# A vision layer on eight cores: another order of the background work in the slots of the middle images

## The chip, the cores and the metric

The kernel runs on the 8 cores of one Trainium2 chip. Each core has its own run of 4 of the 32 images, all weights, and no traffic with the others. The metric is the device time of the slowest core in microseconds, as the median of several runs.

## The reference, cut to what matters

```python
h = tok(x)                                   # gray, two Scharr filters, |.|, mean: 256 x 256 per image
h = h + attn(layernorm(h))
h = h + ffn(layernorm(h))                    # relu(h w1 + b1) w2 + b2

# attn: 16 heads of 64, 256 tokens and 4 memory keys
q, k = l2norm(x @ Wq), l2norm(cat(mem_k, x @ Wk))
dots = 10 * q k^T                            # per head
dots = einsum('hg,bgij->bhij', W_pre_th, dots)
dots = where(causal, mask, dots)
dots = where(dots < 64th largest of the row, mask, dots)
attn = einsum('hg,bgij->bhij', W_post_th, softmax(dots))
out  = (attn @ v) * head_scale * sigmoid(x @ Wg + bg)
return out @ Wo
```

## The kernel before

Everything is float32, and the orders of all engines are written by hand: each engine walks the same schedule in its own program, and semaphores join them.

The 16 heads of 8 query rows make one block of 128 partitions (16 heads x 8 rows), so that the mixing over heads is one product with a 128 x 128 matrix. Two blocks are one slot; an image has 16 slots. In a middle image slots with even numbers take large blocks (queries of the second tile of 128 tokens, `dots1`), odd ones small blocks (`dots0`).

A slot s, in the engines' functions `core` and the step `softmax`:

- SyncE (`regroup`) loads the rows of slot s+4 from `dots0` or `dots1` into one of two buffers `by_row`, once the buffer is free and, for the first slot of a tile, once `dots_ready` says that the tile is written.
- GpSimd adds the causal mask to the scores of slot s+2 (`mask_future`, L634) and multiplies the rows of slot s+3 with the inverse lengths of the keys (`scale_rows`, L647, from `k_rows`).
- TensorE makes the post products of slot s-1 (`post_products`, L810), then the scores of slot s+2 (`score_products`, L795).
- ScalarE copies the probabilities of slot s-1 (`copy_probs`, L1216) and the scores of slot s+2 (`copy_scores`, L1170); at the step `softmax` it scales the mixing matrix of slot s by VectorE's reciprocal (`normalise_mix`, L1202) and takes the exponentials of slot s+1 (`exponentials`, L1193).
- VectorE takes the maximum of slot s+1 (`find_max`, L1476 or L1478), cuts and sums the probabilities of slot s (`cut_and_sum`, L1529), gives the reciprocal of slot s (`give_inverse`, L1539), and then searches the 64th largest value of slot s+1 (`find_cut`, L1507 and L1513), in up to 7 rounds of two instructions for each of the two blocks.

Around these the schedule puts background steps. `SCHEDULE`, which only the middle images 1 and 2 use, says for each slot which steps stand before and behind the softmax. Image 0 has `FIRST_SCHEDULE`, image 3 `LAST_SCHEDULE`. Each engine runs its part of every step in the order of the tuple, behind its `core` of that slot. "prev", "cur" and "next" say whose image the step serves: while image i is in its softmax, image i-1 gets its projection and feed-forward part and image i+1 its edges, norm, q, k and dots.

The steps that the change touches:

- `q` and `k`, units 0 to 3: eight matmul instructions on TensorE (`features`, L862), then two passes of ScalarE, a copy (L1391) and a square (L1392). The squares of q stand in `wide`, which ffn_up uses later.
- `sum_q`, `sum_k`: TensorE sums the squares (L873) after all four units have been copied (`copied`), ScalarE copies the result (L1395). `turn_q`, `turn_k`: TensorE transposes it (L883), ScalarE copies it to `root_q` or `root_k` (L1400).
- `root_q`, `root_k`: GpSimd takes the power -1/2 (L619, L620), one tile of tokens after the other, and for k spreads the result (L625). After the second tile of k it gives `k_root_ready`.
- `k_rows`: TensorE waits for `k_root_ready` (L1088 and following), transposes (L1093), ScalarE copies into `k_rows` (L1324) once GpSimd has scaled the last rows of the current image.
- `dots1`, 16 heads, and `dots0`, 8 units of two heads: TensorE (L898), ScalarE copies with the factor `root_q` (L1308, L1318). The last gives `dots_ready`.
- `xn2_t`, `ffn_up` units 0 to 3 (TensorE L862, ScalarE L1380 into `wide`), `ffn_down` 0 and 1 (TensorE L1024; unit 0 takes the bank and waits until all four units of ffn_up have been copied), `add_output` (VectorE L1687). `add_b2` is GpSimd's (L721).
- `norm2`: VectorE's moments stand in `add_project`, GpSimd (L611 to L615) prepares, ScalarE normalises (L1235).

Four PSUM banks rotate over the background steps in the order of the schedule (`rotate`); `take_bank` waits until the step four places before has been copied. Every engine is in order, so a step that waits holds all that stands behind it on its engine.

Of the kernel before, what the change touches and what calls it, by code (L numbers as in the profile page):

```python
# [66 lines left out]
    5: (("cur", "softmax"),),  # L67
    6: (("prev", "project"), ("cur", "softmax")),
    7: (("cur", "softmax"), ("next", "q", 0, 1)),
    8: (("prev", "add_project"), ("next", "q", 1, 3), ("cur", "softmax"), ("prev", "norm2"), ("next", "q", 3, 4)),  # L70
    9: (("cur", "softmax"), ("next", "k", 0, 1), ("next", "sum_q")),
    10: (("next", "turn_q"), ("next", "root_q", 1, 2), ("next", "root_q", 0, 1), ("cur", "softmax"), ("next", "k", 1, 4)),
    11: (("cur", "softmax"), ("next", "sum_k"), ("prev", "xn2_t"), ("next", "turn_k"), ("next", "root_k", 0, 1)),
    12: (("cur", "softmax"), ("prev", "add_b2"), ("prev", "ffn_up", 0, 1), ("next", "dots1", 0, 8),
        ("next", "root_k", 1, 2), ("next", "dots1", 8, 16)),
    13: (("cur", "softmax"), ("next", "k_rows"), ("next", "dots0", 0, 4), ("prev", "ffn_up", 1, 2),
        ("next", "dots0", 4, 8)),
    14: (("cur", "softmax"), ("prev", "ffn_up", 2, 4)),
    15: (("prev", "ffn_down", 0, 2), ("cur", "softmax"), ("prev", "add_output")),
}  # L80

LAST_SCHEDULE = {
# [44 lines left out]
def vit_layer(nc, x, scharr, Wq, Wk, Wv, W_pre, W_post, mem_k, mem_v, head_scale, Wg, bg, Wo, w1, b1, w2, b2, out):  # L127
# [10 lines left out]
    NP = NB // 2  # L138
# [49 lines left out]
    with ExitStack() as ctx:  # L188
        def sb(name, shape):
            return ctx.enter_context(nc.sbuf_tensor(name, shape, F32))  # L190

        def sem(name):
            return ctx.enter_context(nc.semaphore(name))
# [28 lines left out]
        xn2_t = sb("xn2_t", [P, KT, N])  # L222
# [7 lines left out]
        dots0 = sb("dots0", [P, H, J0])  # L230
        dots1 = sb("dots1", [P, H, J])
# [15 lines left out]
        root_q = sb("root_q", [P, TT, H])  # L247
        root_k = sb("root_k", [P, TT, H])
        k_rows = sb("k_rows", [P, N])
# [93 lines left out]
        by_row_here = [sem(f"by_row_here{i}") for i in range(2)]  # L343
# [763 lines left out]
        def _(act):  # L1107
# [3 lines left out]
            def full(u):  # L1111

                act.wait_ge(pe_act[BANK[u]], tally(pe_act[BANK[u]]))
                return bank(u)


            def both(ins, u, ready):
                ins.then_inc(act_step, 1)

                act.wait_ge(act_step, tally(act_step))  # L1120
                act.sem_inc(bank_free[BANK[u]], 1)
                act.sem_inc(ready, 1)

            def free(ins, u):
                ins.then_inc(bank_free[BANK[u]], 1)
# [112 lines left out]
            def background(step, i, lo=0, hi=1):  # L1238
# [62 lines left out]
                if step == "dots1" and lo == 0 and i == 0:  # L1301

                    act.wait_ge(by_row_here[1], 16 * NP)
                if step == "dots1":
                    for h in range(lo, hi):
                        u = f"first_dots1.{h}" if i is None else f"dots1.{h}"
                        ps = full(u)
                        ins = act.mul(dots1[:, h, :], ps[:, 0:J], root_q[:, 1, h:h + 1])  # L1308
                        both(ins, u, dots_ready) if h == H - 1 else free(ins, u)
# [86 lines left out]
                if step in ("turn_q", "turn_k"):  # L1396
# [5 lines left out]
                    both(ins, step, sums_ready)  # L1402

            run(prologue, background, core, lambda: copy_probs(NP - 1, LAST_ORDER))

            act.wait_ge(out_stored, tally(out_stored, 16 * (1 + TT)))
# [323 lines left out]
```

## Time and profile before

| | us |
|---|---|
| median of 3 runs | 545.34 |
| lowest and highest run | 545.32, 546.99 |
| profiled execution, time | 544.36 |
| its span on the slowest core | 542.6 |
| spans of the eight cores | 538.3 to 542.6 |
| busy: TensorE matmul, VectorE, ScalarE, GpSimd | 460.2, 445.4, 292.8, 181.5 |

The profiled core is core 2; cores 0 and 6 have the same span within 0.1 us. Times in the rows are from the start of its span. A TensorE group counts as busy from its first instruction to the modelled end of its last, so a busy TensorE isn't one at its peak. Square brackets at the end of a row give the idle time of that engine in front of the group and what ended it. The first image ends its slots at about 187, the middle images lie between 187 and 417, the last one behind.

### The profile page before, as it was taken

What the parts mean: (1) busy time and instruction counts of PE and PEld (TensorE: products, weight loads), DVE (VectorE), ACT (ScalarE), POOL (GpSimd) and SP (SyncE); (2) the same over time, 40 slices, a digit from 0 to 9 for tenths busy, and PEclk for the clock granted to TensorE, in tenths of its full rate; (3) what the DMA queues carried; (4) which work ended last, traced back from release to release, by engine and by line L of the source; (5) the groups of instructions that cost most, each with busy time, mean ns of one, the idle gap of its engine ahead of it and who ended that gap; (6) DMA issues with size and microseconds to landing.
All of it is one profiled execution on the core that took longest, in us unless ns stands there. A gap on an engine that the chain in (4) does not pass through costs nothing. (4 is left out here: it accounts for less than half of the span.)

```text
span 542.6 us, 9988 instructions; the slowest of 8 cores (538.3 to 542.6 us)
## 1 busy us (share of the span) xinstructions
PE 460.2 (85%) x2604; PEld 337.8 (62%) x2604; DVE 445.4 (82%) x2284; ACT 292.8 (54%) x947; POOL 181.5 (33%) x359
## 2 busy tenths in 40 slices
PE   6865887979877999899789998989799698679997
PEld 5654653558555546776567656856577456357796
DVE  4427814989997999899999799999989999899932
ACT  3342783656656345757785366576872455635311
POOL 6352332520644243225821333128511211331001
PEclk9995977998966699999999999999789899779899
DMA  6941014201001211111011411111012100310000
GB/s 200 274 154 30 7 15 104 33 6 21 12 7 21 48 53 23 27 30 20 12 21 24 102 19 20 27 23 22 13 26 43 18 15 15 50 20 1 1 21 21
DMA packets 26441, 21.70 MB, mean 40 GB/s; under 512 B 9540, under 2 KB 25092, under 8 KB 26384
## 3 DMA queue, kind: packets, MB, share of 16 engines
q1 hardware_dynamic: 22280, 15.69, 14.9%
q10 hardware_dynamic: 4104, 5.37, 3.0%
q8 instruction: 21, 0.34, 0.2%
q14 instruction: 36, 0.29, 0.2%
HBM read 10.83 MB, written 1.05 MB: 22 GB/s over the span
## 5 line engine op out<-in xcount | busy, mean ns | idle before, releaser
L1513 DVE MAX8 cut<-work 128x8 f32<-128x132 f32 (+20 forms) x588 | 171.3, 331 | 0.4
L1507 DVE MATCH_REPLACE8 work<-cut,work 128x132 f32<-128x132 f32 (+20 forms) x492 | 158.9, 329 | 0.0
L634 POOL TENSOR_TENSOR scores<-scores,future 128x8 f32<-128x8 f32 x128 | 24.7, 214 | 208.5 <-ACTq L1178 206.7
L810 PE MATMUL pt_ps<-mix_n,probs 128*128 128x128 f32 (+15 forms) x400 | 72.4, 307 | 23.4 <-ACT mix_n L1202 23.2
L810 PEld LDWEIGHTS pt_ps<-mix_n,probs 128*128 128x128 f32 (+15 forms) x400 | 48.6, 167 | 53.3 <-ACT mix_n L1202 34.6
L1202 ACT ACTIVATE mix_n<-post_mix,inv_total 128x128 f32<-128x128 f32 x128 | 44.3, 394 | 47.0 <-DVE inv_total L1539 38.3
L1216 ACT COPY pt<-pt_ps 128x128 f32<-128x128 f32 (+16 forms) x196 | 40.8, 264 | 42.8 <-PE pt_ps L810 40.2
L795 PE MATMUL score_ps<-by_row,pre_mix 128*128 128x232 f32 (+16 forms) x136 | 52.3, 476 | 11.4 <-POOL by_row L647 11.1
L647 POOL TENSOR_TENSOR by_row<-by_row,k_rows 128x512 f32<-128x512 f32 (+13 forms) x64 | 50.1, 782 | 29.1 <-DMA by_row<-dots 29.1
L898 PE MATMUL bank<-k_t,q_t 64*128 64x132 f32 (+1 forms) x256 | 45.8, 449 | 11.3 <-ACT wide L1380 4.9
L898 PEld LDWEIGHTS bank<-k_t,q_t 64*128 64x128 f32 x256 | 35.5, 241 | 20.6 <-ACT wide L1380 5.7
L1193 ACT ACTIVATE probs<-scores,neg_max 128x132 f32<-128x132 f32 (+27 forms) x128 | 46.3, 398 | 1.4 <-ACT scores L1170 0.3
L1529 DVE SCALAR_TENSOR_TENSOR probs<-scores,cut,probs 128x260 f32<-128x260 f32 (+24 forms) x100 | 37.7, 412 | 7.2 <-ACT probs L1193 6.4
L1170 ACT ACTIVATE scores<-score_ps 128x136 f32<-128x136 f32 (+16 forms) x68 | 26.2, 393 | 27.8 <-PE score_ps L795 27.2
L1507 DVE MATCH_VALUE_LOAD work<-cut,work 128x8 f32 x492 | 37.0, 75 | 0.4
L795 PEld LDWEIGHTS score_ps<-by_row,pre_mix 128*128 128x128 f32 x136 | 23.9, 216 | 21.1 <-POOL by_row L647 15.4
L862 PE MATMUL bank<-xn_t,wg_sb 128*128 128x256 f32 x128 | 32.1, 406 | 0.0
L1476 DVE MAX8 top<-scores 128x8 f32<-128x124 f32 (+8 forms) x72 | 21.8, 344 | 12.0 <-POOL scores L634 11.7
L977 PE MATMUL bank<-wv_sb,xn_t 128*128 128x512 f32 x64 | 31.6, 635 | 0.0
L862 PEld LDWEIGHTS bank<-xn_t,wg_sb 128*128 128x128 f32 x128 | 26.3, 207 | 6.2 <-issue 2.6
L862 PE MATMUL bank<-xn_t,wq_sb 128*128 128x256 f32 x96 | 24.0, 404 | 5.5 <-ACT xn_t L1385 2.9
L1308 ACT ACTIVATE dots<-bank,root_q 128x260 f32<-128x260 f32 x64 | 26.1, 477 | 3.4 <-PE bank L898 1.8
(190 smaller groups left out, 804.5 us busy)
## 6 DMA issues: line engine op xcount, KB each, us to landing
x_in<-in_x_dram ACTq DMA_DIRECT2D x3, 768.0 KB, 7.3
w_sb<-in_L_ffn_w_dram SPq DMA_DIRECT2D x2, 1024.0 KB, 14.9
by_row<-dots SPq DMA_DIRECT2D x8, 130.0 KB
wq_sb<-in_L_attn_Wq_dram ACTq DMA_DIRECT2D x1, 1024.0 KB, 12.2
wk_sb<-in_L_attn_Wk_dram ACTq DMA_DIRECT2D x1, 1024.0 KB, 14.6
wv_sb<-in_L_attn_Wv_dram SPq DMA_DIRECT2D x1, 1024.0 KB, 10.5
wo_sb<-in_L_attn_Wo_dram SPq DMA_DIRECT2D x1, 1024.0 KB, 13.5
wg_sb<-in_L_attn_Wg_dram SPq DMA_DIRECT2D x1, 1024.0 KB, 15.8
```

What stands on the lines that cost most here:

```text
L647: ins = pool.tensor_tensor(keys, keys, k_rows[:, 0:n - MEM].unsqueeze(1).to_broadcast([P, 2, n - MEM]), ALU.mult)
L795: mm = pe.matmul(score_ps[r][:, at:at + len(ks) * n], pre_mix[:], by_row[:, r, ks[0]:ks[-1] + 1, 0:n], start=True, stop=True)
L810: last_mm = pe.matmul(pt_ps[k][0:j1 - j0, P * t:P * t + P], probs[:, s % 2, k, j0:j1], mix_n[:, s % 2, k, :], start=True, stop=True)
L862: mm = pe.matmul(ps[:, N * e:N * e + N], w[:, c, P * f:P * f + P], src[:, c], start=(c == 0), stop=(c == KT - 1))
L898: mm = pe.matmul(ps[:, n * at:n * at + n], q_t[rows, h // 2, P * t:P * t + P], k_t[rows, h // 2, 0:n], start=True, stop=True)
L977: mm = pe.matmul(ps[:], xn_t[:, c, P * jt:P * jt + P], wv_sb[:, c, 512 * half:512 * half + 512], start=(c == 0), stop=(c == KT - 1))
L1193: act.activation(probs[:, s % 2, k, 0:n], scores[:, s % 4, k, 0:n], ACT.Exp, bias=neg_max[:, s % 2, k:k + 1], scale=-1.0 if negated(order[ ...
L1202: act.mul(mix_n[:, s % 2, k, :], post_mix[:], inv_total[:, s % 2, k:k + 1]).then_inc(mix_ready, 1)
L1216: ins = act.copy(dst, src)
L1507: dve.match_replace(wrk[k], cut8[:, s % 2, k, :], src[k] if r == 1 else wrk[k], TAKEN).then_inc(block_step[k], 1)
L1513: dve.max(cut8[:, s % 2, k, :], wrk[k]).then_inc(block_step[k], 1)
L1529: dve.scalar_tensor_tensor(out=pr, in0=scores[:, s % 4, k, 0:n], scalar=cut8[:, s % 2, k, at:at + 1], in1=pr, op0=ALU.is_ge if kind == "to ...
```

## The change

Only the slots 8 to 15 of `SCHEDULE` get another order, and ScalarE gets one wait. In the new order

- q units 2 and 3 stand a place later (unit 3 in slot 9, where k unit 0 was), and k units 0 to 2 stand in slot 10, unit 3 in slot 11;
- in slot 11 `xn2_t` stands ahead, and k unit 3 and the first four heads of `dots1` stand in front of `sum_k`, `turn_k` and the first root of k;
- in slot 12 eight heads of `dots1` stand in front of ffn_up unit 0, four behind the second root, and `k_rows` stands at the end of slot 12, not in slot 13 behind the softmax;
- in slot 13 two units of `dots0` stand in front of the softmax, and ffn_up unit 2 is added; unit 3 and the first half of ffn_down stand in slot 14, the other half in slot 15;
- ScalarE waits, before it writes `dots1`, until the row loads of the even slots of this image have landed.

```diff
-    8: (("prev", "add_project"), ("next", "q", 1, 3), ("cur", "softmax"), ("prev", "norm2"), ("next", "q", 3, 4)),
-    9: (("cur", "softmax"), ("next", "k", 0, 1), ("next", "sum_q")),
-    10: (("next", "turn_q"), ("next", "root_q", 1, 2), ("next", "root_q", 0, 1), ("cur", "softmax"), ("next", "k", 1, 4)),
-    11: (("cur", "softmax"), ("next", "sum_k"), ("prev", "xn2_t"), ("next", "turn_k"), ("next", "root_k", 0, 1)),
-    12: (("cur", "softmax"), ("prev", "add_b2"), ("prev", "ffn_up", 0, 1), ("next", "dots1", 0, 8),
-        ("next", "root_k", 1, 2), ("next", "dots1", 8, 16)),
-    13: (("cur", "softmax"), ("next", "k_rows"), ("next", "dots0", 0, 4), ("prev", "ffn_up", 1, 2),
-        ("next", "dots0", 4, 8)),
-    14: (("cur", "softmax"), ("prev", "ffn_up", 2, 4)),
-    15: (("prev", "ffn_down", 0, 2), ("cur", "softmax"), ("prev", "add_output")),
+    8: (("prev", "add_project"), ("next", "q", 1, 2), ("cur", "softmax"), ("prev", "norm2"), ("next", "q", 2, 3)),
+    9: (("cur", "softmax"), ("next", "q", 3, 4), ("next", "sum_q")),
+    10: (("next", "turn_q"), ("next", "root_q", 1, 2), ("next", "root_q", 0, 1), ("cur", "softmax"), ("next", "k", 0, 3)),
+    11: (("cur", "softmax"), ("prev", "xn2_t"), ("next", "k", 3, 4), ("next", "dots1", 0, 4), ("next", "sum_k"),
+         ("next", "turn_k"), ("next", "root_k", 0, 1)),
+    12: (("cur", "softmax"), ("prev", "add_b2"), ("next", "dots1", 4, 12), ("prev", "ffn_up", 0, 1),
+         ("next", "root_k", 1, 2), ("next", "dots1", 12, 16), ("next", "k_rows")),
+    13: (("next", "dots0", 0, 2), ("cur", "softmax"), ("next", "dots0", 2, 4), ("prev", "ffn_up", 1, 2),
+         ("next", "dots0", 4, 8), ("prev", "ffn_up", 2, 3)),
+    14: (("cur", "softmax"), ("prev", "ffn_up", 3, 4), ("prev", "ffn_down", 0, 1)),
+    15: (("prev", "ffn_down", 1, 2), ("cur", "softmax"), ("prev", "add_output")),
...
+                if step == "dots1" and lo == 0 and i:
+
+                    act.wait_ge(by_row_here[0], 16 * NP * (i + 1))
```

## Rows read from the trace of the kernel before

**Rows 1.** The page, its costliest group: busy, mean ns, idle before.
```profile
L1513 DVE MAX8 cut<-work 128x8 f32<-128x132 f32 (+20 forms) x588 | 171.3, 331 | 0.4
```

**Rows 2.** Stretches: length, busy PE, PEld, DVE, ACT, POOL (instructions), clock, DMA share, GB/s.
```profile
272.67:280.48 7.81, 6.36 (x39) 4.49 (x39) 7.81 (x50) 6.57 (x23) 1.00 (x4) 1.00 0.23 32
280.48:289.14 8.66, 8.66 (x52) 7.13 (x50) 8.09 (x50) 7.67 (x27) 1.89 (x4) 1.00 0.12 16
...
300.61:307.41 6.80, 6.80 (x81) 5.09 (x78) 4.30 (x12) 1.75 (x7) 0.52 (x1) 1.00 0.66 165
...
394.33:405.07 10.74, 10.74 (x56) 8.52 (x56) 8.09 (x50) 8.46 (x31) 1.87 (x4) 0.84 0.11 15
...
193.90:307.41 113.51, 103.52 (x599) 76.46 (x598) 106.65 (x561) 72.27 (x235) 42.45 (x76) 0.98 0.17 31
307.41:419.98 112.57, 102.24 (x578) 75.78 (x578) 105.67 (x560) 71.95 (x234) 41.71 (x75) 0.95 0.14 24
```

**Rows 3.** Timeline of VectorE, image 1: start, length, group.
```profile
271.04 0.50 DVE L1476 MAX8 top<-scores 128x8 f32<-128x140 f32 x2
...
278.85 0.47 DVE L1476 MAX8 top<-scores 128x8 f32<-128x124 f32 x2
...
301.91 0.69 DVE L1575 SCALAR_TENSOR_TENSOR heads_t<-gate_t,bank 128x512 f32<-128x512 f32 x1 [0.58 <-PE bank L842]
```

**Rows 4.** Timeline of ScalarE, image 1.
```profile
249.90 0.57 ACT L1391 COPY k_t<-bank 128x512 f32<-128x512 f32 x1
...
262.50 0.25 ACT L1400 COPY root_k<-bank 128x16 f32<-128x16 f32 x2 [0.18 <-ACT xn_t L1362]
...
266.26 0.69 ACT L1202 ACTIVATE mix_n<-post_mix,inv_total 128x128 f32<-128x128 f32 x2 [2.58 <-DVE inv_total L1539]
...
268.13 6.64 ACT L1308 ACTIVATE dots<-bank,root_q 128x260 f32<-128x260 f32 x16
```

**Rows 5.** Timeline of TensorE, image 1.
```profile
247.72 1.07 PE L873 MATMUL bank<-wide,head_sel 128*32 128x256 f32 x16
...
251.40 0.44 PE L883 MATMUL bank<-ident,x_in 128*128 128x128 f32 x2 [1.00 <-ACTq L1122]
251.67 5.35 PE L862 MATMUL bank<-xn_t,wk_sb 128*128 128x256 f32 x24
...
268.28 5.77 PE L898 MATMUL bank<-k_t,q_t 64*128 64x260 f32 x26 [2.45 <-ACT wide L1380]
273.99 1.58 PE L810 MATMUL pt_ps<-mix_n,probs 128*128 128x128 f32 x8
...
276.04 0.38 PE L1093 MATMUL bank<-ident,x_in 128*128 128x128 f32 x2
...
298.57 0.88 PE L842 MATMUL bank<-pt,v_sb 128*64 128x256 f32 x8
```

**Rows 6.** Timeline of GpSimd, image 1.
```profile
262.95 0.27 POOL L619 TENSOR_SCALAR root_k<-root_k 128x16 f32<-128x16 f32 x1 [1.04 <-ACTq L1122]
...
266.70 0.36 POOL L634 TENSOR_TENSOR scores<-scores,future 128x8 f32<-128x8 f32 x2
...
273.09 0.30 POOL L625 TENSOR_SCALAR x_in<-root_k 128x128 f32<-128x128 f32 x1
276.89 0.37 POOL L634 TENSOR_TENSOR scores<-scores,future 128x8 f32<-128x8 f32 x2 [3.51 <-ACTq L1178]
```

**Rows 7.** Timelines of TensorE and VectorE in image 0, slots 12 and 13.
```profile
156.41 0.69 PE L1093 MATMUL bank<-ident,x_in 128*128 128x128 f32 x2 [3.13 <-POOLq L738]
...
159.07 2.07 PE L810 MATMUL pt_ps<-mix_n,probs 128*128 128x128 f32 x8
...
165.97 0.40 DVE L1529 SCALAR_TENSOR_TENSOR probs<-scores,cut,probs 128x172 f32<-128x172 f32 x1 [2.22 <-ACT probs L1193]
```

**Rows 8.** Two stretches of image 1, ahead of and behind a fall of the granted clock.
```profile
265.40:268.80 3.40, 0.95 (x6) 0.47 (x5) 3.40 (x27) 2.54 (x8) 2.89 (x6) 1.00 0.00 0
268.80:272.20 3.40, 3.40 (x16) 3.39 (x17) 3.33 (x22) 3.29 (x9) 3.12 (x3) 0.50 0.00 0
```

## Prediction

> **What bounds the kernel now.** I read the page first: of the engines VectorE has the highest share that can't be overlapped by itself, and its two costliest groups are the rounds of the top-64 search, 588 of the one kind alone [rows 1]. Then the stretches between the reciprocals (L1539) that close a slot: image 1 takes 113.5 us from its slot 1 to that of image 2, with VectorE busy for 106.7, image 2 takes 112.6 with 105.7 [rows 2]. So a middle image has about 7 us of idle VectorE, and only this can be won; whatever makes VectorE wait longer is lost in full, since it goes from slot to slot without slack.
>
> I call "inv n" the reciprocal of slot n. In image 1 on this core inv 12 comes at 266.2 [rows 4], inv 13 at 272.7, inv 14 at 280.5, inv 15 at 289.1, the next image's inv 0 at 300.6 [rows 2]. VectorE idles 0.6 us in the stretch behind inv 14 and 2.5 us behind inv 0 [rows 2], there in three waits for TensorE's `values`, of which one is shown [rows 3]. TensorE starts the values at 298.57 [rows 5]: it is behind, after a hole of 2.45 us at 268.28 in which it waited for free banks [rows 5], because ScalarE stood 2.58 us waiting for inv 12 [rows 4]. This hole is what the change can fill. In image 2 the stretch behind inv 14 is 10.74 us with VectorE busy for 8.09, at a mean clock of 0.84 [rows 2].
>
> **What VectorE needs, and when.** At each slot's end it takes the maximum of the next slot's scores (L1476), then the probabilities of the current one. It takes the maximum of slot 14 at 271.04 and that of slot 15 at 278.85 [rows 3]; GpSimd's mask, the last step ahead of it, starts at 266.70 and 276.89 [rows 6]. The slack is 4.3 us minus the mask's 0.36 at the first and 1.6 us at the second. I lay the changed order out with the durations of image 1.
>
> **Part 1: the q unit.** ScalarE's order here is tied to VectorE: `norm2` waits for its moments, which don't move, then come the copies of slot 9, its softmax, and behind them k unit 0, copied from 249.90 [rows 4]. In the changed order this place is that of q unit 3, whose two passes take about 1.07 us (0.57 is the one in the row). TensorE's `sum_q` needs q unit 3 copied: it starts at 250.97, not at 247.72 [rows 5], 3.25 us later, and with it what stands behind it in TensorE's order: the post products of slot 9, the scores of slot 12, `turn_q`. A hole of 1.00 us ahead of `turn_q` [rows 5] takes up that much of it, so the three k units of slot 10, which start at 251.67 and take 5.35 [rows 5], start 2.2 us later, at about 253.9. The number of k units behind `turn_q` in slot 10 stays at three, so nothing gives this back; what would fill the new hole of TensorE (k unit 0) has been moved behind it. VectorE wants the masks of slots 12 and 13 in the meantime; they come 1 to 2 us later. Slack at the masks further on is 1.6 and 4 us, so I take no loss there, and at most 0.5.
>
> **Part 2: slot 11.** Ahead of `sum_k` now stand k unit 3 and four heads of the second tile. On ScalarE these are 1.07 us and 4 of 16 heads that take 6.64 us [rows 4], 1.66 us. And `turn_k` follows `sum_k` at once, where the transposes of xn2 stood between: some 0.7 us of waiting for the copy (it is 1.00 at `turn_q` with products between [rows 5]). Together 3.4 us, and 2.2 from part 1: the key sums, copied by 262.75 [rows 4], come 5.6 us later, at 268.35.
>
> **Part 3: GpSimd.** It takes the first root of k from 262.95 to the mask at 266.70 [rows 6], 3.7 us, in front of that mask. From 268.35 this ends at 272.0, and the mask of slot 14 at 272.4, where VectorE wants it at 271.04: it waits 1.3 us. The second root ends at 273.39 [rows 6], 10.4 us after the sums (root, mask and scaling, b2, root). In the new order that is 278.8.
>
> **Part 4: `k_rows` in slot 12.** It needs that second root, and it now stands in front of the post products of slot 12 and the scores of slot 15 on TensorE, no longer behind them. Now the post products start at 273.99 and `k_rows` at 276.04 [rows 5]; then `k_rows` starts at 278.8, the post products at 279.2, 5.2 us later, and the mask of slot 15 comes at 282.0, not 276.89. VectorE, 1.3 us late, wants it at 280.15 and gets it at 282.35: 2.2 us. Then it wants the probabilities of slot 14, and ScalarE has two units of the first tile put in front of that softmax: four half-wide copies at 0.28 us (estimate, 0.415 for a full one [rows 4]), 1.1; the mix, 0.6 to 0.7 [rows 4]; negation and two exponentials, taken at 1.0 together as they are operations of like width; ready at 284.6; VectorE was there at 282.8: 1.8 us. Together 1.3 + 2.2 + 1.8 = 5.3 us of new waits by inv 14. The trace has a stretch with just this order, image 0: there TensorE stands 3.13 us in front of `k_rows`, then runs the post products, and VectorE waits 2.22 us for the probabilities [rows 7]. That is the lower bound of this part; its sums had come before inv 12, here they come 2 us behind it.
>
> **Part 5: slots 13 to 15.** Moving ffn_up and half of ffn_down forward removes nothing, and after `k_rows` TensorE has the same work ahead of it as before, 5.2 us later. What is added is a wait: the first half of ffn_down needs ffn_up unit 3 copied, and this copy stands behind the softmax of slot 14 on ScalarE, which waits for inv 14. I lay it out at 1.4 us of idle TensorE, with the post products of slot 14 and the scores of slot 17 queued behind it (VectorE wants those only at the end of slot 15). The values start at 304.5, not at 298.57: 5.2 and half of the 1.4, since the waits for banks at `dots0` shrink, +5.9. The 0.6 us that VectorE idles behind inv 14 go. VectorE comes to the values at 305.6 and must still wait for each of the four groups: image 1 ends +5.9 us.
>
> The new semaphore wait (row loads of slot 14) costs nothing: GpSimd has scaled these rows before it takes the root at 262.95 [rows 6], and ScalarE gets to the wait after 265.
>
> **Image 2.** The same 5.3 us of new waits, but 2.6 us that it loses now behind inv 14 are covered by them; the last image's slot 0 puts only two value groups in front of its first softmax, which come some 0.8 us later against VectorE (estimate: the 0.7 that TensorE is further behind than VectorE). 5.3 - 2.6 + 0.8 = 3.5 us. Images 0 and 3 keep their orders.
>
> **Sum.** 5.9 + 3.5 = 9.4 us. The profiled execution had a span of 542.6 and a time of 544.36; the median of the runs is 545.34, 1.0 above it. 544.36 + 9.4 = 553.8 in the profile, 554.7 as a median.
>
> **The clock.** In the hole ahead of 268.8 TensorE was busy 0.95 of 3.40 us, and the next 3.4 us were granted 0.50, the lower of its levels, 1.2 GHz [rows 8]. The new order makes a hole of some 5 us ahead of `sum_q` and one of 2 us ahead of `k_rows`. The Trainium skill ("TensorE: Matmul & The Clock Gate", Part 1) says that the clock gate follows how busy the engine has recently been; by it the new holes bring further slow stretches, and the trace agrees in the row just cited. I carry this as a rival with a price from rows: in image 0, behind the wait for `k_rows`, the eight post products took 2.07 us [rows 7] against 1.58 [rows 5].
>
> **The rivals.**
> (a) The forecast, waits for `k_rows`: 554.7. Chance 0.53.
> (b) The same with a lowered clock on the path: 0.5 us on the post products, as much on the scores, and the k units (1.8 us each) at half rate for 3.4 us. 1 to 2 us per image: 557.5. Chance 0.14. For it: rows 7 and 8. Against: the holes may fall across two stretches.
> (c) Part 1 is absorbed and only parts 2 to 4 act: the sums 3.3 us late, the post products of slot 12 at 276.9, 2.8 us of waits by inv 14, the values 1.3 to 2.7 us late. 2 to 2.7 for image 1, 0 to 2 for image 2: 548.5. Chance 0.13. Against: `sum_q` can't start before a copy whose place is fixed by VectorE.
> (d) Faster. The hole of 2.45 us is filled with four heads and TensorE runs ahead: the values start 2.5 us sooner and the idle time behind inv 14 and inv 0 goes, 0.6 + 2.4 in image 1 and up to 2.6 + 0.4 in image 2: 6 us at best, 3 as a middle: 542.3. This decides if the key sums come by 264.4: then the second root is there at 274.8, before the slack of 1.6 us at the mask of slot 15 is used. For it: that slack, and that `dots1` is copied at 0.415 us a head by a ScalarE that has 2.6 us free. Against: k unit 3 and four heads are 2.7 us on ScalarE by themselves. Chance 0.14.
> (e) It does what it says (TensorE's hole is filled) and loses as much at `k_rows`: within 0.3%, 545.5. Chance 0.06.
>
> **How the numbers follow.** A measurement here can tell 0.3%, 1.6 us, from no change. Slower by more: (a), (b), (c) = 0.80; within: 0.06; faster: 0.14. The range reaches from (e), 545, over (c) to the upper end of (b), 559.5, and leaves out (d) and the outermost of (b).
>
> **What would show it.** After: `k_rows` (L1093) in the middle images with 1 us or more of idle TensorE ahead of it, released by GpSimd; `sum_q` directly behind the copies of q unit 3, with idle TensorE of 4 us or more ahead of it; waits of VectorE for scores and probabilities in the stretch from inv 13 to inv 14 of some 4 us; that from inv 14 to inv 15 without idle VectorE; TensorE idle in front of ffn_down. I am wrong if the key sums come within 2 us of their present place, or if the stretch between inv 13 and inv 14 stays at 7.8 us.

## The result and the profile after

The changed kernel is slower: 574.88 us as a median against 546.16 of the kernel before measured beside it, a ratio of 1.053 (interval 1.041 to 1.064). Measured again later, beside many more runs of the kernel before, it was 563.95 against 553.96, with a ratio of 1.027 (1.015 to 1.039). The two results differ mostly by one thing: in runs of both kernels the granted clock of TensorE can fall to 0.81 for some 160 us, on two neighbouring cores or on more (the section on why the prediction was wrong has rows of such a core; of the kernel before only core spans of up to 589 us with a mean clock down to 0.77 show it). So I compare stretches of single cores that had no such time, and come back to it at the end.

On such cores the sum of the two middle images still differs by some microseconds, with the places at which the clock falls to 0.50: on the eight cores of the profiled kernel before it lies between 226.1 and 228.4 us, on the four of the changed kernel between 239.8 and 242.1. I show core 2 of both, which is at the low end of each. This is core 2 of the changed kernel, the stretches of [rows 2], here with that from inv 12 to inv 13 as well (the columns are those of rows 2):

```profile
190.62:312.19 121.57, 105.79 (x599) 76.25 (x598) 107.06 (x561) 72.29 (x236) 42.26 (x77) 0.96 0.16 29
312.19:430.45 118.26, 102.04 (x578) 73.53 (x578) 106.42 (x559) 71.94 (x234) 40.86 (x75) 0.97 0.14 23
263.51:272.18 8.67, 6.70 (x48) 4.27 (x47) 6.51 (x44) 6.67 (x21) 5.27 (x7) 1.00 0.01 2
272.18:284.99 12.81, 10.50 (x57) 7.37 (x56) 8.01 (x50) 7.75 (x27) 5.85 (x7) 0.87 0.15 21
284.99:293.51 8.52, 6.88 (x35) 5.64 (x35) 8.05 (x50) 6.57 (x23) 0.57 (x3) 1.00 0.12 14
304.98:312.19 7.21, 7.21 (x89) 5.36 (x85) 4.30 (x12) 1.76 (x8) 0.91 (x3) 1.00 0.59 156
```

Image 1 takes 121.57 us, not 113.51, image 2 118.26, not 112.57: together 239.8 against 226.1, +13.7 us. VectorE has hardly more work (0.4 and 0.8 us); the stretches up to inv 13 and up to inv 14 have 2.2 and 4.8 us of it idle. They are 2.2 and 5.0 us longer than before, so most of what image 1 lost is lost there. The timeline of VectorE names what it waited for, first the mask of slot 14 and of slot 15, then the probabilities:

```profile
270.49 0.52 DVE L1480 MAX8 top<-scores 128x8 f32<-128x140 f32 x2 [2.09 <-POOL scores L635]
...
280.92 0.49 DVE L1480 MAX8 top<-scores 128x8 f32<-128x124 f32 x2 [2.48 <-POOL scores L635]
283.72 0.36 DVE L1533 SCALAR_TENSOR_TENSOR probs<-scores,cut,probs 128x140 f32<-128x140 f32 x1 [2.32 <-ACT probs L1194]
```

And the timeline of TensorE shows both holes, ahead of `sum_q` and ahead of `k_rows`, and a third ahead of ffn_down (lines are 1 higher than in rows 5):

```profile
247.92 1.94 PE L874 MATMUL bank<-wide,head_sel 128*32 128x256 f32 x16 [6.54 <-ACT wide L1396]
249.78 1.14 PE L811 MATMUL pt_ps<-mix_n,probs 128*76 128x128 f32 x4
...
251.77 5.34 PE L863 MATMUL bank<-xn_t,wk_sb 128*128 128x256 f32 x24
...
276.90 0.44 PE L1094 MATMUL bank<-ident,x_in 128*128 128x128 f32 x2 [2.31 <-POOLq L739]
277.18 1.48 PE L811 MATMUL pt_ps<-mix_n,probs 128*128 128x128 f32 x8
278.58 1.25 PE L796 MATMUL score_ps<-by_row,pre_mix 128*128 128x264 f32 x2
...
292.80 3.69 PE L1025 MATMUL bank<-w_sb,wide 128*128 128x256 f32 x16 [1.62 <-issue]
...
303.35 0.88 PE L843 MATMUL bank<-pt,v_sb 128*64 128x256 f32 x8
```

GpSimd's first root of k now stands in front of a mask that VectorE is already waiting for, and the second sets when `k_rows` can start:

```profile
266.36 0.27 POOL L620 TENSOR_SCALAR root_k<-root_k 128x16 f32<-128x16 f32 x1 [4.80 <-ACTq L1123]
...
270.10 0.36 POOL L635 TENSOR_TENSOR scores<-scores,future 128x8 f32<-128x8 f32 x2
...
276.50 0.30 POOL L626 TENSOR_SCALAR x_in<-root_k 128x128 f32<-128x128 f32 x1
280.52 0.36 POOL L635 TENSOR_TENSOR scores<-scores,future 128x8 f32<-128x8 f32 x2 [3.72 <-ACTq L1179]
```

What my layout had not in it is the column of the clock. Stretches of the same core, ahead of `sum_q`, from `sum_q` on, and behind `k_rows`:

```profile
241.40:244.50 3.10, 0.00 (x0) 0.00 (x0) 3.10 (x20) 2.56 (x8) 0.36 (x2) 0.99 0.00 0
244.50:251.30 6.80, 3.38 (x22) 1.99 (x23) 6.80 (x44) 3.77 (x12) 1.18 (x3) 0.50 0.10 17
...
278.60:282.00 3.40, 3.40 (x20) 2.48 (x19) 0.49 (x2) 1.74 (x8) 0.36 (x2) 0.50 0.32 54
```

After the empty stretch the clock is at 0.50, the lower level of 1.2 GHz, for 6.8 us, and `sum_q`, the post products of slot 9 and the scores of slot 12 run in that time: `sum_q` takes 1.94 us, not 1.07. After the hole of 2.31 us it falls again, and this time the scores of slot 15 run in it, for which VectorE waits: 1.25 us.

The kernel before was not free of such stretches, and in image 2 it had more of them. Core 2 of the kernel before, image 2, beside its 3.4 us of image 1 in [rows 8]:

```profile
381.40:388.20 6.80, 6.06 (x26) 5.67 (x26) 6.73 (x46) 6.34 (x16) 5.14 (x6) 0.50 0.01 2
395.10:398.50 3.40, 3.40 (x17) 2.47 (x17) 3.40 (x23) 1.59 (x6) 1.26 (x1) 0.50 0.02 5
```

And core 2 of the changed kernel, its one such stretch of image 2:

```profile
367.40:374.20 6.80, 4.38 (x25) 2.67 (x26) 6.80 (x45) 3.21 (x11) 0.73 (x1) 0.50 0.11 20
```

So the two images have 13.6 us at 0.50 before and 17.0 us after. What changed is less how long the clock is low than which products run in that time.

### The profile page after: what moved, and what is told of

Read it like the earlier page. It is cut to its first block and busy times, and to the rows that moved or that the text cites. A ratio compares the mean times of both kernels' runs of the same rounds, so it can differ in the third digit from the quotient of the medians.

```text
span 568.4 us, 9982 instructions; the slowest of 8 cores (548.3 to 568.4 us)
## 1 busy us (share of the span) xinstructions
PE 482.8 (85%) x2604; PEld 348.5 (61%) x2604; DVE 446.0 (78%) x2284; ACT 292.7 (51%) x947; POOL 180.3 (32%) x359
## 5 line engine op out<-in xcount | busy, mean ns | idle before, releaser
L811 PE MATMUL pt_ps<-mix_n,probs 128*128 128x128 f32 (+15 forms) x400 | 74.4, 314 | 24.4 <-ACT mix_n L1203 24.4
L811 PEld LDWEIGHTS pt_ps<-mix_n,probs 128*128 128x128 f32 (+15 forms) x400 | 50.5, 173 | 55.0 <-ACT mix_n L1203 34.9
L796 PE MATMUL score_ps<-by_row,pre_mix 128*128 128x232 f32 (+16 forms) x136 | 54.8, 496 | 12.1 <-POOL by_row L648 11.8
L899 PEld LDWEIGHTS bank<-k_t,q_t 64*128 64x128 f32 x256 | 31.1, 220 | 19.9 <-ACT dots L1312 6.4
L796 PEld LDWEIGHTS score_ps<-by_row,pre_mix 128*128 128x128 f32 x136 | 25.1, 227 | 21.7 <-POOL by_row L648 15.7
L863 PE MATMUL bank<-xn_t,wg_sb 128*128 128x256 f32 x128 | 34.2, 426 | 0.0
L978 PE MATMUL bank<-wv_sb,xn_t 128*128 128x512 f32 x64 | 33.1, 659 | 0.0
L863 PEld LDWEIGHTS bank<-xn_t,wg_sb 128*128 128x128 f32 x128 | 27.5, 216 | 6.8 <-issue 2.7
L1025 PE MATMUL bank<-w_sb,wide 128*128 128x256 f32 x96 | 23.7, 404 | 5.0 <-issue 2.9
L863 PE MATMUL bank<-xn_t,w_sb 128*128 128x256 f32 x96 | 27.7, 446 | 0.2
```

The costliest lines, as they stand in the source:

```text
L796: mm = pe.matmul(score_ps[r][:, at:at + len(ks) * n], pre_mix[:], by_row[:, r, ks[0]:ks[-1] + 1, 0:n], start=True, stop=True)
L811: last_mm = pe.matmul(pt_ps[k][0:j1 - j0, P * t:P * t + P], probs[:, s % 2, k, j0:j1], mix_n[:, s % 2, k, :], start=True, stop=True)
L863: mm = pe.matmul(ps[:, N * e:N * e + N], w[:, c, P * f:P * f + P], src[:, c], start=(c == 0), stop=(c == KT - 1))
L899: mm = pe.matmul(ps[:, n * at:n * at + n], q_t[rows, h // 2, P * t:P * t + P], k_t[rows, h // 2, 0:n], start=True, stop=True)
L978: mm = pe.matmul(ps[:], xn_t[:, c, P * jt:P * jt + P], wv_sb[:, c, 512 * half:512 * half + 512], start=(c == 0), stop=(c == KT - 1))
```

## The experiments

The number for each is the sum of the two middle images on the core whose rows are shown, one without the 0.81 clock in these images; the range over all such cores of the profiled execution stands beside it. Before it is 226.1 (226.1 to 228.4), changed 239.8 (239.8 to 242.1). These ranges are 1 to 4 us wide, where the times of the slowest core spread by 10 and more. In the expectations O stands for the theory that the order of the steps costs the time and C for the one that the granted clock does. All edits are of `SCHEDULE` unless said.

**Undo k_rows alone.**

```diff
-    12: (..., ("next", "root_k", 1, 2), ("next", "dots1", 12, 16), ("next", "k_rows")),
-    13: (("next", "dots0", 0, 2), ("cur", "softmax"), ("next", "dots0", 2, 4), ...
+    12: (..., ("next", "root_k", 1, 2), ("next", "dots1", 12, 16)),
+    13: (("next", "dots0", 0, 2), ("cur", "softmax"), ("next", "k_rows"), ("next", "dots0", 2, 4), ...
```

> The changed kernel with k_rows put back behind the softmax of slot 13. Theory O (order): TensorE no longer holds the post products of slot 12 back for the second root of k, they start 2.3 us sooner, VectorE's waits between inv 13 and inv 14 fall from 4.8 to about 2 us per middle image, and on a die with full clock the cores end about 4 us sooner than those of the changed kernel (552 to 557), at 548 to 550. Theory C (clock): what makes the changed kernel slow is the empty stretch of TensorE ahead of sum_q, after which the granted clock falls; that stretch stays, so a die stays at 0.81 for some 100 us or more and the time stays at 565 or more.

Measured, core 0, images 1 and 2 and the stretch from inv 13 to inv 14:

```profile
203.16:322.05 118.89, 105.41 (x599) 75.88 (x598) 106.99 (x562) 72.39 (x235) 42.35 (x77) 0.97 0.16 30
322.05:438.27 116.22, 102.58 (x578) 73.91 (x578) 105.93 (x560) 72.04 (x234) 40.86 (x75) 0.97 0.14 23
...
285.02:294.29 9.27, 9.27 (x53) 6.34 (x52) 7.91 (x51) 7.20 (x25) 4.58 (x6) 1.00 0.20 29
```

235.1 (236.2 on the only other core): 4.7 us less. The idle time in front of inv 14 falls from 4.8 to 1.4. The time of the slowest core stayed at 575.0, which is what C said, with the 0.81 clock on 6 of 8 profiled cores in these images and on the other two before them; so the time can't speak for or against the order here. The stretches say what O said. The 12 core spans with a mean clock of 0.895 or more had a median of 551.4 us, above the 548 to 550 of O, against 554.8 of ten such spans of the changed kernel.

**Undo the q and k units alone.**

```diff
-    8: (("prev", "add_project"), ("next", "q", 1, 2), ("cur", "softmax"), ("prev", "norm2"), ("next", "q", 2, 3)),
-    9: (("cur", "softmax"), ("next", "q", 3, 4), ("next", "sum_q")),
+    8: (("prev", "add_project"), ("next", "q", 1, 3), ("cur", "softmax"), ("prev", "norm2"), ("next", "q", 3, 4)),
+    9: (("cur", "softmax"), ("next", "k", 0, 1), ("next", "sum_q")),
...
-  ("next", "k", 0, 3) in slot 10, ("next", "k", 3, 4) in slot 11
+  ("next", "k", 1, 4) in slot 10
```

> The changed kernel with the units of q and k put back into their old places (q unit 3 in slot 8, k unit 0 in slot 9, k units 1 to 3 in slot 10), all else as changed. O: the key sums come 2 to 4 us sooner than in the changed kernel, k_rows waits for less than 1 us, VectorE waits under 2 us in slots 12 and 13, full-clock cores at 543 to 547. C: the empty stretch ahead of sum_q is gone, and with it the long stretch at 0.81: the time falls from 575 to 545 to 550, by more than O gives.

```profile
193.84:309.92 116.08, 105.01 (x599) 75.65 (x598) 106.87 (x562) 72.16 (x235) 42.04 (x76) 0.99 0.16 30
309.92:425.68 115.76, 102.94 (x579) 74.23 (x579) 106.07 (x559) 71.50 (x234) 41.78 (x75) 0.97 0.14 23
```

231.8 (231.8 to 235.1): 8.0 us less, the largest effect of undoing one part. The wait for the mask of slot 14 is gone (0.1 us of idle VectorE up to inv 13 in place of 2.2). The core spans, 541.8 to 554.4, are above what O said. C missed too: none of the eight profiled cores had the 0.81 clock, but the median time was 566.9, not 545 to 550.

**Key sums ahead of the four heads.**

```diff
-    11: (("cur", "softmax"), ("prev", "xn2_t"), ("next", "k", 3, 4), ("next", "dots1", 0, 4), ("next", "sum_k"),
-         ("next", "turn_k"), ("next", "root_k", 0, 1)),
+    11: (("cur", "softmax"), ("next", "k", 3, 4), ("next", "sum_k"), ("prev", "xn2_t"), ("next", "turn_k"),
+         ("next", "root_k", 0, 1), ("next", "dots1", 0, 4)),
```

> The changed kernel with k unit 3, sum_k, turn_k and the first root of k put ahead of the four heads in slot 11. O: the key sums come about 2.3 us sooner, all behind them as well, VectorE's waits in slots 12 and 13 fall by 3 to 4 us of 7 per middle image, full-clock cores at 546 to 549. C: nothing changes for the clock, a die at 0.81 as in the changed kernel, time above 565.

```profile
194.81:314.81 120.00, 104.55 (x599) 75.55 (x598) 107.07 (x562) 72.28 (x236) 41.91 (x76) 0.97 0.16 29
314.81:432.20 117.39, 102.79 (x578) 74.30 (x578) 106.03 (x559) 71.81 (x234) 41.18 (x75) 0.96 0.14 23
```

237.4 (238.1 on the only other core): 2.4 us less. O is right in direction and too large: I had said 3 to 4 us per image, it is 1.6 and 0.9. Cores without the low clock had 550.0 and 554.5, not 546 to 549. The three parts that were undone so far give 4.7, 8.0 and 2.4 us, more than the 13.7 together: they act on the same waits and don't add up.

**k_rows early, on the kernel before, alone.**

```diff
-        ("next", "root_k", 1, 2), ("next", "dots1", 8, 16)),
-    13: (("cur", "softmax"), ("next", "k_rows"), ("next", "dots0", 0, 4), ("prev", "ffn_up", 1, 2),
+        ("next", "root_k", 1, 2), ("next", "dots1", 8, 16), ("next", "k_rows")),
+    13: (("cur", "softmax"), ("next", "dots0", 0, 4), ("prev", "ffn_up", 1, 2),
```

> The kernel before with only k_rows moved to the end of slot 12. The second root is there at 273.4, TensorE gets to the place at 273.9. O: no wait, k_rows takes 0.4 us in front of the post products, VectorE has 1.6 us of slack: no change within 0.3% (545 to 547). Rival (the place of k_rows costs by itself, as in image 0): 2 to 3 us per middle image, 550 or more.

```profile
193.44:306.49 113.05, 102.87 (x599) 75.98 (x598) 106.54 (x562) 72.00 (x235) 42.66 (x76) 0.98 0.17 31
306.49:416.77 110.28, 99.77 (x578) 73.70 (x578) 105.52 (x560) 71.40 (x234) 41.86 (x75) 0.98 0.15 25
```

223.3 (223.3 to 225.1): 2.8 us less than before, where neither O nor its rival had a gain. So the place of `k_rows` costs nothing by itself, even the reverse; it costs where the root isn't there. The same step is worth +4.7 us in one order and -2.8 in the other. Of the 2.8 us, 2.3 are of image 2, whose mean clock is 0.98 here and 0.95 before; how much of them is the order and how much the clock no run shows.

**Fill the holes.** The changed kernel with products whose result is overwritten, ahead of the waits:

```diff
+                    if step == "sum_q":
+                        fill_ps = take_bank(step)
+                        for _ in range(12):
+                            pe.matmul(fill_ps[:, 0:N], ident[:], w1_sb[:, 0, 0:N], start=True, stop=True)
                     for n in range(FT // 2):
                         copied(f"{step[-1]}.{n}")
...
+                    for _ in range(5):
+                        pe.matmul(ps[:, 0:N], ident[:], w1_sb[:, 0, 0:N], start=True, stop=True)
+                    pe.wait_ge(k_root_ready, tally(k_root_ready))
```

> The changed kernel with 12 extra products on TensorE (256 columns each, their result is overwritten) ahead of sum_q and 5 ahead of k_rows, where it stands empty; nothing that is computed changes. Theory O: the waits of the order stay, the two middle images together take 236 to 240 us on cores with full clock, and a lowered clock comes as often as in the changed kernel. Theory C: the granted clock doesn't fall to 0.5 behind the holes (10 us at 0.5 in image 1 become 3 or less), the restart that follows such a fall is gone, and most cores no longer go to 0.81 from about 257 on: the time falls to 556 or less.

```profile
192.50:311.36 118.86, 110.38 (x633) 80.91 (x632) 107.38 (x561) 72.19 (x235) 42.04 (x76) 1.00 0.16 30
311.36:427.45 116.09, 107.46 (x612) 78.84 (x612) 106.31 (x559) 71.84 (x234) 41.11 (x75) 1.00 0.14 23
```

235.0 (235.0 to 235.9), with the granted clock at 1.00 throughout. Doing more work makes the two images 4.8 us shorter: this is what the clock at 0.50 costs the changed kernel. 8.9 us over the kernel before stay. They are not the order alone in a strict sense, since the 226.1 us of the kernel before hold its own 13.6 us at 0.50, and no run fills the holes of that kernel. Both theories had a part of it. What C said of the time did not come: it was 577.8, with none of the profiled cores going to 0.81 from 257 us on, but two with it from 26 us and four from 452 us or later. The whole spans don't show the gain either: the two cores without 0.81 had 552.4 and 547.9 us, in the changed kernel such cores had 548.3 to 556.8.

**The q unit late, alone, on the kernel before; and the same with the hole filled.**

```diff
-    8: (("prev", "add_project"), ("next", "q", 1, 3), ("cur", "softmax"), ("prev", "norm2"), ("next", "q", 3, 4)),
-    9: (("cur", "softmax"), ("next", "k", 0, 1), ("next", "sum_q")),
-    10: (..., ("cur", "softmax"), ("next", "k", 1, 4)),
-    11: (("cur", "softmax"), ("next", "sum_k"), ...
+    8: (("prev", "add_project"), ("next", "q", 1, 2), ("cur", "softmax"), ("prev", "norm2"), ("next", "q", 2, 3)),
+    9: (("cur", "softmax"), ("next", "q", 3, 4), ("next", "sum_q")),
+    10: (..., ("cur", "softmax"), ("next", "k", 0, 3)),
+    11: (("cur", "softmax"), ("next", "k", 3, 4), ("next", "sum_k"), ...
```

> The kernel before with only the q unit later (q 2 behind norm2, q 3 in slot 9, k 0 to 2 in slot 10, k 3 at the head of slot 11 in front of sum_k). Theory O: the key sums come 3.3 us later, the mask of slot 14 still in time, k_rows waits up to 1 us behind the scores of slot 15; the two middle images take 226 to 229 us at full clock, the time is within 0.5% of before. Theory C: TensorE stands empty for 6 us ahead of sum_q, and that alone sends most cores to 0.81 from slot 10 of image 1 on: 560 or more, more than before measured beside it.

> The q unit late alone, with 12 extra products ahead of sum_q where TensorE stands empty (their result is overwritten). Without them the two middle images took 232.9 us, 6.8 more than before. My layout had at most 3 us for this part. O: the rest is the granted clock at 0.5 behind the hole: filled, the two images take 227 to 229.5 us. Rival (the order itself costs it): they stay at 232 or more.

Here not only the q units but also the k units stand later than before, as in the change (the diff above). The second has the 12 products ahead of `sum_q` of the kernel above, and nothing else added. Core 2 of the first, then core 2 of the second:

```profile
189.36:307.02 117.66, 106.94 (x599) 78.17 (x598) 107.00 (x562) 72.21 (x235) 42.30 (x76) 0.96 0.16 30
307.02:422.43 115.41, 102.91 (x578) 75.35 (x578) 105.95 (x560) 71.72 (x234) 41.39 (x75) 0.96 0.14 23
```

```profile
191.12:305.78 114.66, 107.51 (x623) 80.00 (x622) 106.87 (x561) 71.97 (x235) 42.33 (x76) 1.00 0.17 31
305.78:417.66 111.88, 104.59 (x602) 77.93 (x602) 105.83 (x559) 71.63 (x234) 41.42 (x75) 1.00 0.15 24
```

233.1 without filling (230.2 to 234.2, median 233.5), 226.5 with it, where the clock stayed at 1.00; on the other seven cores of that run, with other falls of the clock, it was 228.5 to 229.1 (median of the eight 228.6). So the q unit a slot later costs 7 us (median 226.8 before), and about 5 of them are not its lateness but the clock behind the hole that it makes. This is the clearest of the runs: my expectation for the first had priced the lateness alone, at at most 3 us, and missed; that for the second came. C missed in the time: 562.05 us against 562.94 of the kernel before beside it, and no profiled core at 0.81 in these images. Filled, the time was 557.6 against 553.96, ratio 1.002 (0.994 to 1.010).

**The late slots alone.** On the kernel before, `k_rows` early and the slots 13 to 15 of the change.

```diff
     12: as in the kernel with k_rows early
-    13 to 15: as before
+    13 to 15: as changed
```

> The kernel before with k_rows at the end of slot 12 and the slots 13 to 15 of the change (two units of dots0 in front of the softmax, ffn_up and half of ffn_down sooner); slots 8 to 11 as before. With k_rows alone moved the two middle images took 223.3 us. Theory O: the two units in front of the softmax make VectorE wait 0.4 to 1 us for the probabilities of slot 14, ffn_down waits 1.4 us for the copy of ffn_up, TensorE comes to the values about 1 us later: 224 to 226.5 us. Rival (the early half of ffn_down frees slot 15): 221 to 223.

```profile
192.38:306.76 114.38, 103.91 (x599) 76.48 (x598) 106.74 (x562) 72.06 (x235) 42.55 (x76) 0.99 0.16 31
306.76:419.43 112.67, 101.99 (x578) 75.41 (x578) 105.24 (x560) 71.13 (x234) 41.59 (x75) 0.97 0.15 24
```

227.1 (226.0 to 228.5), 3.7 us more than with `k_rows` early alone, where I had said 1 to 3. There is no gain in these slots as a whole; what the two units of `dots0` in front of the softmax cost and what the earlier ffn_down costs or gives no run separates.

**The early heads alone, with k_rows early.**

```diff
+    11: (..., ("next", "turn_k"), ("next", "root_k", 0, 1), ("next", "dots1", 0, 4)),
+    12: (..., ("prev", "ffn_up", 0, 1), ("next", "dots1", 4, 8), ("next", "root_k", 1, 2), ("next", "dots1", 8, 16), ("next", "k_rows")),
```

> The kernel before with k_rows at the end of slot 12 and four heads of dots1 at the end of slot 11, behind turn_k and the root (with the new wait of ScalarE). O: ScalarE copies them in the 2.6 us in which it waits for inv 12, TensorE's hole there is filled, k_rows meets its root about 1.5 us before it is there and waits; the values come 0 to 2 us sooner: the two middle images 220 to 223.5 us, the time 0.5 to 1% below before. If the wait for the root passes 1.6 us, VectorE waits and it is 224 or more.

```profile
189.86:303.65 113.79, 104.02 (x599) 75.47 (x598) 108.15 (x561) 71.71 (x235) 42.62 (x76) 0.99 0.17 31
303.65:414.01 110.36, 101.49 (x580) 74.77 (x580) 104.86 (x559) 71.19 (x234) 41.52 (x75) 0.97 0.15 24
```

224.2 (224.2 to 226.4), 0.8 more than without the heads, where 220 to 223.5 had been expected. The kernel also has the new wait of ScalarE. The hole of 2.45 us, that on which rival (d) stood, is mostly filled, and it brings nothing, since TensorE then waits for the root of k in front of `k_rows`. From TensorE's timeline on the same core, the first product behind the hole and `k_rows`:

```profile
264.57 3.64 PE L898 MATMUL bank<-k_t,q_t 64*128 64x260 f32 x18 [0.83 <-ACT wide L1383]
269.79 0.44 PE L1093 MATMUL bank<-ident,x_in 128*128 128x128 f32 x2 [1.58 <-POOLq L738]
```

**The slots 8 to 11 alone, beside the changed kernel itself.**

```diff
     8 to 11: as changed; 12: ("next", "dots1", 4, 8) in place of ("next", "dots1", 0, 8); 13 to 15: as before
```

> The kernel before with the slots 8 to 11 of the change (q unit later, k unit 3 and four heads in front of sum_k), with k_rows, ffn_up and ffn_down in their old places. Theory O: the key sums come as late as in the changed kernel, VectorE waits some 2 us for the mask of slot 14 and 1 to 2 us further on; the two middle images take 231 to 235 us at full clock (226.1 before, 239.8 changed). L: if it is these slots that draw the clock down, as many cores are lowered as in the changed kernel.

> The changed kernel itself, beside the next three on one chip. Theory L (the new order draws the granted clock down to 0.81 more often): most cores are at 0.81 for some 160 us, 60% or more of the core spans above 560 us, time 570 to 580, while the kernel before beside it has about 40% of its cores lowered. Theory N (it was the chip or the hour): the same share of lowered cores as in the kernel before.

Images 1 and 2, core 0 of the first, core 6 of the second:

```profile
194.59:312.53 117.94, 105.81 (x599) 76.78 (x598) 106.90 (x561) 72.27 (x235) 42.44 (x76) 0.96 0.16 30
312.53:426.33 113.80, 103.58 (x578) 75.39 (x578) 105.19 (x559) 71.90 (x234) 41.65 (x75) 0.96 0.14 24
```

```profile
191.80:313.91 122.11, 105.83 (x599) 76.26 (x598) 107.33 (x561) 72.30 (x235) 42.03 (x76) 0.96 0.16 29
313.91:432.16 118.25, 102.04 (x578) 73.53 (x578) 106.44 (x560) 71.94 (x234) 41.09 (x75) 0.97 0.14 23
```

231.7 (231.6 to 232.7) and 240.4 (240.3 to 246.8). The slots 8 to 11 make 5.6 of the 13.7 us by themselves; the ratios of these two kernels to the one before were 1.013 (1.001 to 1.024) and 1.027 (1.015 to 1.039), neither of them clearly above 2%. In the second, 9 of 32 core spans were at or above 561.2 us, with a mean clock under 0.895; the rest had a median of 556.6, against 541.2 of the 122 spans of the kernel before with a mean clock above that. In the first measurement of the changed kernel 38 of 48 were low. The kernel before beside the second had 62 of 184 low, 34% against 28%. So in this measurement N holds and L fails; it doesn't say why the first had so many.

**k_rows early, again.**

> The kernel before with only k_rows at the end of slot 12, once more and with more rounds, as the best version so far: the two middle images 223.3 us again (226.1 before), cores at full clock at 537 to 543 with a median 2 us below those of the kernel before, the time 0 to 0.5% below it if the lowered cores don't hide it.

The two images took 223.3 us again (223.3 to 225.0), the median of the spans at full clock was 539.2 us against 541.2 of the kernel before, the median time 551.48 against 553.96. The ratio is 0.999 (0.990 to 1.007): the gain of 2 to 3 us is shown in the stretches and not in the time, which the low clock spreads by more than that. It is the best order that I found.

## Why the prediction was wrong

The sign, the place and the chain were right, the size was not: 554.7 with an upper end of 559.5, and the time came out as 574.9. Of the signs named in advance, one didn't come: the stretch from inv 14 to inv 15 kept 0.5 us of idle VectorE (0.6 before).

Part 1 to part 4, as positions. Inv 8 came 3.3 us sooner in the profile after (237.2, not 240.5), so I take my layout minus 3.3. `sum_q` was laid out at 247.7 and came at 247.92. The k units behind it: 250.6, came at 251.77. The first root of k starts at 265.1, came at 266.36. `k_rows` 275.5, came at 276.90. The mask of slot 15 at 278.7, came at 280.52. The values at 301.2, came at 303.35. `sum_q` was met to 0.2 us; behind it 0.9 us were added, by as much as `sum_q` itself took longer, and never lost again, and behind the second hole another 0.4 to 0.8. Of VectorE's waits I had 1.3, 2.2 and 1.8 us, and there were 2.09, 2.48 and 2.32.

**The step that failed** is "The clock". I had both holes and the row that shows what follows such a hole [rows 8], and still laid out every product behind them at full clock, and put the lowered one into rival (b) at a chance of 0.14 and 1 to 2 us an image. The stretch behind the first hole came in both images on all four cores of the profile without 0.81, that behind the second in image 1 on all four and in image 2 on one. The filled kernel measures it: 4.8 of 13.7 us. Without it the two images cost 235.0 - 226.1 = 8.9 us, where my sum had 9.4 against the same kernel before, and in image 1 of the filled kernel VectorE idles 1.0 us up to inv 13 and 3.8 up to inv 14, where my layout had 1.3 and 4.0. So the waits of the order were priced rightly and the clock at nothing. The other lowered clock, 0.81, had no term and no rival at all; it is the larger part of the miss in the time, and stands below. By the Trainium skill ("TensorE: Matmul & The Clock Gate", Part 1) the clock gate follows how busy the engine has been, which is what the stretches 241.4 to 251.3 above show: no product for 3.10 us, then 0.50.

**Part 5.** "Moving ffn_up and half of ffn_down forward removes nothing" fits the runs. Its cost looks too small: the sum had 0.7 us an image for it, and the late slots alone cost 3.7 us in two images (227.1 against 223.3). But those slots also hold the two units of `dots0` in front of the softmax, which belong to part 4, so that no run gives the term by itself. The wait ahead of ffn_down, laid out at 1.4 us, measured 1.62.

**Image 2**, 3.5 by my sum, took 5.7 us more, image 1 8.1 where I had 5.9: the same 2.2 each. That image 1 costs more was right, and so was the reason: behind inv 14 of image 2 VectorE idled 2.6 us before, in the stretch that holds the low clock of 395.1 to 398.5, and in the changed kernel it idles 0.1 there:

```profile
406.85:414.88 8.03, 6.39 (x32) 5.34 (x32) 7.97 (x51) 6.10 (x21) 0.57 (x3) 1.00 0.12 15
```

**The rivals.** (b) had the mechanism that was missing from the sum, at 2 to 4 us in two images where 4.8 were measured. (Its own prices give 556.7 to 558.7, the range's upper end is 559.5.) (c), that part 1 is absorbed, fell: taking off the 3.3 us, the first root of k starts 6.7 us later than before (266.36 against 262.95), not 3.3, and VectorE waits 6.9 us by inv 14, not 2.8. (d) fell: its hole can be filled, and nothing comes of it. (e) fell for the change, but it describes the kernel with the early heads alone: the hole falls from 2.45 to 0.83 us, and 1.58 are lost in front of `k_rows`.

**The rest of the time.** The first measurement has 28.7 us between the medians. On cores without the low clock it is 13.7 us in the two images and some 15 of the whole span (median 556.6 against 541.2, above). The other 13 us, by difference, are the granted clock of 0.81. That the second measurement's difference of 10.0 us lies close to my 9.4 is luck: the kernel before had lowered cores beside it, too. The row for core 7, stretches of images 1 and 2 in it and behind it:

```profile
259.00:275.00 16.00, 14.08 (x76) 9.40 (x74) 12.93 (x80) 12.03 (x37) 9.57 (x12) 0.81 0.06 11
280.00:385.00 105.00, 98.63 (x486) 70.05 (x486) 82.89 (x406) 55.37 (x184) 24.04 (x57) 0.81 0.16 31
425.00:456.00 31.00, 24.63 (x180) 17.64 (x178) 29.00 (x124) 12.90 (x47) 5.64 (x16) 1.00 0.18 33
```

The two images took 126.4 and 125.5 us there. No step of mine had it, since no core of the profile before shows it. Whether the new order calls it stays open. For it: 16 cores had it in images 1 and 2 in the profiles of the changed kernel, of that with `k_rows` behind and of that with the key sums ahead, and on 14 of them it began some microseconds behind the fall to 0.50 at `sum_q` of image 1 (on ten between 257 and 260 us, on four, which ran some 8 us later by then, between 265 and 267); and beside the kernel before with 22 of 56 core spans low, these last two had 36 and 32 of 48. Against: the kernel with only the q unit late has the same hole ahead of `sum_q` and none of its profiled cores showed it in images 1 and 2; the kernel with the early heads, without that hole, had it on four cores from 230 or 240 us on; the changed kernel measured again didn't either, and had 9 of 32 low; and the kernel before had it on 22 of 56, 24 of 56 and 62 of 184 core spans.

## What to carry to other kernels

A hole that the new order makes on TensorE is not only its length: here the products behind it ran at half the clock for 3.4 or 6.8 us, behind most of the holes though not all. So lay out what stands directly behind every new hole at half rate too, ask whether the bound engine waits for it, and look where such stretches lie in the kernel before. When a step that waits (here `k_rows` on a root of GpSimd) is moved ahead of products, count when its input is ready in the new order, not in the old: the same move came with 2.8 us less where the root was just there (some of it perhaps the clock) and with 4.7 more where it was not. And before reading a ratio off a program on all cores, compare the stretches of single cores with the granted clock beside them: here they differed by 1 to 4 us between cores where the times spread by 10 and more, and the clock in them says by what.

## What the hardware showed that I had not expected

Adding 17 products per image to TensorE made two images 4.8 us shorter, and 12 products about 5 us where the q unit alone was late. The granted clock stayed at 1.00, or fell to 0.50 for less time.

Besides the levels 1.00 and 0.50 there is a granted share of 0.81 that holds for about 160 us and comes on two neighbouring cores together (0 and 1, 2 and 3 and so on), sometimes on more than one such pair. It began at three places of this program: at about 25 us, between 230 and 267 us, and from 440 us on. In images 1 and 2 it cost the changed kernel 12 us (251.9 against 239.8); the first place costs about 9 us, as the time up to inv 1 of image 1 shows (197 to 205 us on such cores, median 201.4, against 186 to 199, median 192.1).
